# A cross-attention block and eight experts on one core: down weights scaled in fp32, x added in the VectorE pass, norm sums from the gate product, and the last expert laid anew

## The edit

The down weights are rounded and scaled in fp32 on GpSimd (wd2), so that their scales need no row of their own: the TensorE step that made it (rows2) and its ScalarE copy are gone, and the second product has fp32 operands. x is added by the VectorE pass that scales the product; GpSimd's separate sum is gone. For batches 0 and 1 the mean comes from a ninth column of the gate product and the sum of squares from ScalarE (square2), in place of VectorE's statistics. The place of a token is computed with the expert's number in the TensorE sum and one fewer small pass. The orders of all engines change, and some filler matmuls are gone. For the last expert, its hidden transposes stand between the halves of the expert before, and its high and low products go into two banks. Diff, cut; the two product orders ahead of this stretch are changed in like manner.

```diff
-        y1 = rows_w
+        qa2 = ints[:, :, 0:J * I].rearrange("p b (c i) -> p b c i", c=J)
+        wd2 = ints[:, :, J * I:J * I + 2 * K * I].bitcast(F32).rearrange("p b (c i) -> p b c i", c=K)
...
@@ -119,7 +121,7 @@
         q2r = sb("q2r", [P, B, 2 * J])
         q2g = sb("q2g", [P, B, J])
 
-        row = sb("row", [P, B, J, ROW])
...
         st2 = sb("st2", [P, B, J, 6])
         mv2 = sb("mv2", [P, B, J, 2])
         ve2 = sb("ve2", [P, B, J])
...
         YB = bk[3][:, 1, :]
-        XD = bk[1][:, 0, :]
+        YL, ZL = bk[0][:, 0, :], bk[0][:, 1, 0:D]
...
             def round2(b):
 
                 pool.wait_ge(quant2, b + 1)
-                nc.gpsimd.tensor_scalar(qb2[:, b], qf2[:, b], -ROUND, 1.0, ALU.add, ALU.mult).then_inc(rounded2, 1)
-
-            def residual(b):
-
-                pool.wait_ge(y1_ready, b + 1)
-                nc.gpsimd.tensor_tensor(row[:, b, :, 0:D], x[:, b], y1[:, b], ALU.add).then_inc(x1_ready, 1)
+                for k in range(K):
+                    nc.gpsimd.tensor_scalar(wd2[:, b, k], qf2[:, b, J + k], -ROUND, q2s[:, b, J + k:J + k + 1],
+                                            ALU.add, ALU.mult)
+                nc.gpsimd.tensor_scalar(qa2[:, b], qf2[:, b, 0:J], -ROUND, 1.0, ALU.add, ALU.mult).then_inc(rounded2, 1)
 
             def rstd2(b):
 
-                pool.wait_ge(var2_ready, b + 1)
+                if b < SUMMED:
+                    pool.wait_ge(square2_ready, b + 1)
+                    nc.gpsimd.tensor_scalar(ve2[:, b], ve2[:, b], 1.0 / D, LN_EPS, ALU.mult,
+                                            ALU.add).then_inc(guard3_ready, 1)
+                    pool.wait_ge(guard3_ready, b + 1)
+                    mean = row[:, b, :, ROW]
+                else:
+                    pool.wait_ge(var2_ready, b - SUMMED + 1)
+                    mean = nm2[:, b]
                 nc.gpsimd.tensor_tensor(row[:, b, :, RSTD], ve2[:, b], mhalf[:], ALU.pow).then_inc(rstd2_ready, 1)
                 pool.wait_ge(rstd2_ready, b + 1)
-                nc.gpsimd.tensor_tensor(row[:, b, :, SHIFT], nm2[:, b], row[:, b, :, RSTD],
+                nc.gpsimd.tensor_tensor(row[:, b, :, SHIFT], mean, row[:, b, :, RSTD],
                                         ALU.mult).then_inc(shift2_ready, 1)
 
             def scatter(b):
@@ -368,7 +378,7 @@
                     pool.wait_ge(consts, 7)
                 for j in range(J):
                     nc.gpsimd.indirect_dma_start(
-                        scratch, bass.IndirectOffsetOnAxis(ap=slot[:, b, j:j + 1], axis=0), row[:, b, j, :], None,
+                        scratch, bass.IndirectOffsetOnAxis(ap=slot[:, b, j:j + 1], axis=0), row[:, b, j, 0:ROW], None,
                         bounds_check=E * C - 1, oob_is_err=False).then_inc(rows_scattered, 16)
 
             pool.wait_ge(dve_consts, 1)
@@ -380,37 +390,33 @@
...
             round1(3, 0)
-            act_product(1)
             act_product(2)
             root_2(1)
             round2(0)
+            root_2(2)
             act_product(3)
-            root_2(2)
             root_2(3)
-            residual(0)
             round2(1)
             round2(2)
+            round2(3)
             rstd2(0)
-            round2(3)
-            residual(1)
-            residual(2)
             scatter(0)
-            residual(3)
             rstd2(1)
             rstd2(2)
+            rstd2(3)
             scatter(1)
-            rstd2(3)
             scatter(2)
             scatter(3)
 
...
                                                 bias=sh1[:, b, j:j + 1])
                 last.then_inc(xn_ready, 1)
 
+            def square2(b):
+
+                act.wait_ge(mean2_ready, b + 1)
+                for j in range(J):
+                    last = nc.scalar.activation(xn2[:, b, j], row[:, b, j, 0:D], ACT.Square,
+                                                bias=row[:, b, j, ROW:ROW + 1], accum_out=ve2[:, b, j:j + 1])
+                last.then_inc(square2_ready, 1)
+
             def norm2(b):
 
                 act.wait_ge(shift2_ready, b + 1)
@@ -506,16 +520,11 @@
                                                 scale=q2r[:, b, c:c + 1], bias=ROUND)
                 last.then_inc(quant2, 1)
 
-            def move_row2(b):
-
-                act.wait_ge(row2_ready, b + 1)
-                nc.scalar.activation(drow[:, b], bk[b][:, 1, 0:D], ACT.Copy).then_inc(row2_moved, 1)
-
             def move2(b):
 
                 act.wait_ge(t5_ready, b + 1)
...
+                nc.scalar.activation(wT2[:, b], bk[b][:, 1, 0:D], ACT.Copy).then_inc(moved2, 1)
 
             def move3(b):
 
...
             scale2(2)
+            quantise2(1)
             scale2(3)
-            quantise2(1)
+            move3(0)
             quantise2(2)
-            move3(0)
             move2(1)
             quantise2(3)
             move2(2)
-            move_row2(1)
-            move_row2(2)
-            move_row2(3)
+            square2(0)
+            move3(1)
+            move2(3)
             norm2(0)
-            move2(3)
-            move3(1)
             move3(2)
+            square2(1)
+            split_high(0)
             move3(3)
             norm2(1)
             norm2(2)
+            split_high(1)
             norm2(3)
-            split_high(0)
-            split_high(1)
-            nc.scalar.activation(unused[:], mhalf[:, 0:1], ACT.Gelu_apprx_tanh)
+            gelu_table()
             for e in range(NEAR):
                 near_rows(e)
...
             nc.vector.memset(powers[:, 1], 0.5)
             nc.vector.memset(mhalf[:], -0.5)
             nc.vector.memset(spread[:], 1.0 / D)
-            nc.vector.memset(wgc[:], 0.0).then_inc(wide_clear, 1)
+            nc.vector.memset(wgc[:, :, E:E + 1], -1.0 / D)
+            nc.vector.memset(wgc[:, :, E + 1:P], 0.0)
+            for e in range(E):
+                nc.vector.memset(expert_no[:, e:e + 1], float(e))
             nc.vector.memset(ones[:], 1.0).then_inc(dve_consts, 1)
 
...
-                dve.wait_ge(row2_moved, b + 1)
                 dve.wait_ge(dve_c, q2g_written[b])
                 for j in range(J):
-                    ins = nc.vector.scalar_tensor_tensor(out=y1[:, b, j], in0=bk[b][:, 0, j * D:(j + 1) * D],
-                                                         scalar=q2g[:, b, j:j + 1], in1=drow[:, b],
-                                                         op0=ALU.mult, op1=ALU.mult)
-                ins.then_inc(y1_ready, 1)
+                    ins = nc.vector.scalar_tensor_tensor(out=row[:, b, j, 0:D], in0=bk[b][:, 0, j * D:(j + 1) * D],
+                                                         scalar=q2g[:, b, j:j + 1], in1=x[:, b, j],
+                                                         op0=ALU.mult, op1=ALU.add)
+                ins.then_inc(x1_ready, 1)
 
             def stats2(b):
 
...
-                lg = bk[b][:, 1, 0:J * P].rearrange("p (j e) -> p j e", e=P)[:, :, 0:E]
+                wide = bk[b][:, 1, 0:J * P].rearrange("p (j e) -> p j e", e=P)
+                lg = wide[:, :, 0:E]
                 top = mark(nc.vector.tensor_reduce(lmax[:, b], lg, AX, ALU.max))
-                nc.vector.tensor_copy(row[:, b, :, LOGIT:ROW], lg)
+                nc.vector.tensor_copy(row[:, b, :, LOGIT:ROW + 1], wide[:, :, 0:E + 1]).then_inc(mean2_ready, 1)
                 dve.wait_ge(dve_c, top)
                 for j in range(J):
...
                                         ALU.is_equal).then_inc(onehot_ready, 1)
-                nc.vector.tensor_scalar(base[:, b], pmax[:, b], -float(C), float(C * E), ALU.mult, ALU.add)
+                nc.vector.tensor_scalar(base[:, b], pmax[:, b], -float(C), float(C * E + C), ALU.mult, ALU.add)
 
             def place(b):
 
@@ -774,11 +787,9 @@
                 link(nc.vector.tensor_tensor(locm[:, b], bk[b][:, 1, J * P:J * P + J * E].rearrange("p (j e) -> p j e", e=E),
                                              onehot[:, b], ALU.mult))
                 link(nc.vector.tensor_reduce(loc[:, b], locm[:, b], AX, ALU.add))
-                link(nc.vector.tensor_scalar(over[:, b], loc[:, b], float(C), DROPPED, ALU.is_ge, ALU.mult))
-                for j in range(J):
-                    ins = nc.vector.scalar_tensor_tensor(out=slot[:, b, j:j + 1], in0=loc[:, b, j:j + 1],
-                                                         scalar=base[:, b, j:j + 1], in1=over[:, b, j:j + 1],
-                                                         op0=ALU.add, op1=ALU.add)
+                link(nc.vector.tensor_tensor(over[:, b], loc[:, b], base[:, b], ALU.is_ge))
+                ins = nc.vector.scalar_tensor_tensor(out=slot[:, b], in0=over[:, b], scalar=DROPPED, in1=loc[:, b],
+                                                     op0=ALU.mult, op1=ALU.add)
                 ins.then_inc(slot_ready, 1)
 
             def slot_onehot(b):
...
             down_amax(3)
+            gate_up(3)
+            scales2(1)
             amax2(3)
             expert_out(0)
```

(207 more changed lines are left out.)

34 lines of the change are left out of this document (16 added, 18 removed).

## What the kernel has to compute

```python
def _smooth_quant_linear(x, w):
    s = jnp.sqrt(jnp.maximum(amax_x, EPS) / jnp.maximum(amax_w, EPS))
    xs, ws = x / s, w * s
    x_q = jnp.clip(jnp.round(xs / x_scale), -QMAX, QMAX)   # x_scale: row amax / 127
    w_q = jnp.clip(jnp.round(ws / w_scale), -QMAX, QMAX)
    return x_q @ w_q.T * x_scale * w_scale.T

def _expert_forward(xe, guw, dw):
    gate, up = jnp.split(_smooth_quant_linear(xe, guw), 2, axis=-1)
    return _smooth_quant_linear(jax.nn.silu(gate) * up, dw)

x = x + tanh(g_xattn) * vmap(_expert_forward)(layernorm(x), gate_up, down)
h = layernorm(x)                    # 1024 tokens
logits = h @ w_gate                 # argmax picks one of 8 experts
# place of a token in its expert: running count; over 128 is dropped
h1 = gelu(einsum('ecd,edf->ecf', dispatched, w1))      # F = 1024
x = x + tanh(g_ffn) * (gate_prob * einsum('ecf,efd->ecd', h1, w2))
```

## The kernel as it stood

| What | Value |
| --- | --- |
| median time | 134.75 us |
| time of the profiled execution | 133.97 us |
| span of its profile | 132.2 us |
| granted TensorE clock, mean | 0.984 |
| PE busy | 109.4 us (83%) |
| DVE busy | 93.8 us (71%) |
| ACT busy | 76.9 us (58%) |
| POOL busy | 51.0 us (39%) |

### Its profile

How to read it: one execution, slowest core, us unless ns; L and a number is a source line. 1 busy time by engine, 2 the same in 40 slices (tenths; PEclk the granted TensorE clock), 3 DMA queues, 4 the chain that set the end, 5 groups by cost and what they waited for, 6 DMA issues and landing times.

```text
span 132.2 us, 1943 instructions
## 1 busy us (share of the span) xinstructions
PE 109.4 (83%) x613; PEld 77.7 (59%) x613; DVE 93.8 (71%) x257; ACT 76.9 (58%) x154; POOL 51.0 (39%) x86
## 2 busy tenths in 40 slices
PE   1979876996569877879679999999999999999640
PEld 0477645974339446856434684857667685948520
DVE  2769897599899899998193739677786767666620
ACT  1456879997869811518932759492745638191300
POOL 7446655458883669687700002020201102020202
PEclk9999998699999999999999999999999999999998
DMA  4999999998192033572249999999810001010001
GB/s 105 365 289 257 255 348 388 342 383 292 46 290 80 5 108 131 136 307 83 77 137 293 387 392 353 381 362 392 295 40 0 33 0 40 0 40 0 32 15 40
DMA packets 16714, 24.85 MB, mean 188 GB/s; under 512 B 1352, under 2 KB 14665, under 8 KB 15680
## 3 DMA queue, kind: packets, MB, share of 16 engines
q1 hardware_dynamic: 14848, 21.60, 49.1%
q0 software_dynamic: 768, 2.08, 4.4%
q10 hardware_dynamic: 1088, 1.05, 2.4%
HBM read 20.50 MB, written 4.28 MB: 187 GB/s over the span
## 4 chain that ended last, share of the span: by engine, by line
PE 51%; DVE 20%; ACT 9%; POOL 7%; issue 4%; DMA 4%; POOLq 1%; SPq 1%; DVEq 0%
PE bk L1104 21%; PE bk L1127 11%; PE bk L1129 6%; PE bk L1116 5%; DMA x<-in_x 4%; ACT w2p L538 3%; DVE rows_w L736 2%; DVE am L723 2%; POOL slot_rows L370 2%; DVE am L670 2%; POOL sc L320 2%; DVE onehot L766 1%; DVE q2s L725 1%; ACT wide_a L466 1%; PE bk L982 1%
## 5 line engine op out<-in xcount | busy, mean ns | idle before, releaser
L427 POOL DMA_INDIRECT out<-scrow,gr x8 | 7.8, 975 | 56.2 <-DVE scrow L893 56.2
L1127 PE MATMUL bk<-w2p,hh 128*128 128x512 f32 x64 | 25.8, 442 | 1.1 <-DVE hl L808 1.1
L1104 PE MATMUL bk<-w_sb,rows_w 128*128 128x512 f32 x48 | 22.2, 595 | 2.1 <-ACT rows_w L528 2.1
L620 ACT ACTIVATE hh<-bk 128x512 fp32r<-128x512 f32 x16 | 8.7, 594 | 18.1 <-PE bk L1116 18.1
L799 DVE TENSOR_TENSOR w2p<-w_sb,w2p 128x1024 fp32r<-128x1024 f32 x12 | 14.1, 1221 | 6.0 <-ACT w2p L538 3.1
L1129 PE MATMUL bk<-w2p,hl 128*128 128x256 f32 x64 | 18.0, 281 | 0.0
L1127 PEld LDWEIGHTS bk<-w2p,hh 128*128 128x128 f32 x64 | 12.0, 188 | 5.5 <-issue 1.7
L1104 PEld LDWEIGHTS bk<-w_sb,rows_w 128*128 128x128 f32 x48 | 8.4, 191 | 9.6 <-issue 7.2
L611 ACT ACTIVATE wide_a<-bk 128x512 f32<-128x512 f32 x16 | 9.5, 598 | 6.8 <-PE bk L1104 6.7
L1129 PEld LDWEIGHTS bk<-w2p,hl 128*128 128x128 f32 x64 | 12.1, 189 | 1.7 <-issue 1.7
L808 DVE TENSOR_TENSOR hl<-bk,hh 128x512 fp32r<-128x512 f32 x16 | 10.3, 684 | 3.2 <-ACT hh L620 3.1
(11 more groups left out here) (147 smaller groups left out, 234.3 us busy)
## 6 DMA issues: line engine op xcount, KB each, us to landing
w_sb<-in_w SPq DMA_DIRECT2D x12, 1024.0 KB, 5.8
slot_rows<-empty SPq DMA_DIRECT2D x1, 1068.0 KB, 12.3
cw<-in_ctx_gu ACTq DMA_DIRECT2D x4, 256.0 KB, 5.1
x<-in_x SPq DMA_DIRECT2D x4, 256.0 KB, 4.8
cw<-in_w SPq DMA_DIRECT2D x1, 1024.0 KB, 5.4
out<-row SPq DMA_DIRECT2D x4, 256.0 KB
x<-in_w SPq DMA_DIRECT2D x1, 1024.0 KB
wide_a<-in_w SPq DMA_DIRECT2D x1, 1024.0 KB, 6.0
```

Source lines behind the costliest of these rows:

```text
L620: nc.scalar.activation(hh[:, e % 2, 4 * m:4 * m + 4].rearrange("p n c -> p (n c)"), HT[:, m, :], ACT.Copy).then_inc(hhigh_ready, 1)
L1104: ins = nc.tensor.matmul(HB[e % 2][:, m, :], xgT[:, e % B, k], wv[:, k, m * 512:(m + 1) * 512], start=(k == 0), stop=(k == K - 1))
L1127: nc.tensor.matmul(YB, hh[:, e % 2, n], w2p[:, e % 2, n].rearrange("p a d -> p (a d)"), start=(n == 0), stop=False)
```

## Measured

The kernel now needs 3.9% less time.

| What | Before | After |
| --- | --- | --- |
| median time | 134.53 us | 128.95 us |
| ratio, with its 95% interval | | 0.9607 [0.9569, 0.9644] |
| time of the profiled execution | 133.97 us | 129.0 us |
| span of its profile | 132.2 us | 127.3 us |
| PE busy | 109.4 us (83%) | 108.5 us (85%) |

A forecast was written before the change was run, and what follows sets the result against it. Experts run back to back on TensorE, so time lies before their start, held by ScalarE then VectorE's chain, and in the last expert: 1.4 + 2.3 + 1.7 = 5.4 us, giving 129.3 us, range 126.5 to 132.5 us.

The forecast's parts named there:

- ScalarE's order: Before the experts: moving ScalarE's second-weight splits into earlier gaps starts them about 1.4 us earlier, until the dispatch products bind.
- VectorE's shorter chain: VectorE's chain of choices before the dispatch products: of roughly 4 us taken off, 2.3 us counted on the path.
- the last expert: At the end: TensorE's wait and one VectorE pass go, a 0.45 us half transpose is exposed; about 1.7 us less.
- the statistics of two batches: In VectorE's chain: taking them off saves half of 3.0 us and the small passes behind them.
- The separate sum: In each batch's chain before dispatch: the change takes the separate sum of 1.28 us out.
- The clock: First stage or dispatch: clock halves some 8 us, squares delay norms; 6 us or more, about 136 us; slower chance 0.05.

## Looking back

### Why the prediction was right, and what in it was not

The forecast was 129.3 us, from three terms: 1.4 us for ScalarE's order, 2.3 us for VectorE's shorter chain, 1.7 us for the last expert. Measured were 128.95 us. The main cause is the pass that adds x while it scales the second product. With x put back on GpSimd and everything else of the change kept, the kernel took 134.97 us where the changed kernel took 128.09 and the kernel before 134.44 us on the same chip: without this pass nothing of the gain is left. The 6.9 us by the medians, or 5.8 us between two executions with the full clock at the first expert, are what the pass is worth among the new orders, which are laid for it. They are not a share that adds to the other terms. What the pass alone would give in the kernel before was not run, and neither was the new order of GpSimd, which also takes the norm of batch 3 out from behind two scatter issues.

- **ScalarE's order, forecast 1.4 us: right.** ScalarE split the weights of two experts after its last norm, and the copy that releases the first expert stood behind. With the splits alone moved in the kernel before, it took 132.31 instead of 133.72 us, and ScalarE then waited for the dispatch products.
- **VectorE's chain, forecast 2.3 us: too small by 0.9 us, and the parts wrong.** The two terms ahead of the experts, 1.4 and 2.3 us, forecast a start 3.7 us earlier; it came 4.56 us earlier. The failed step is the one that counted the statistics of two batches, taken from VectorE's chain, as part of the relief. With those statistics put back on VectorE and all else of the change kept, the kernel took 126.74 us (125.75 to 127.76), against 127.2 to 129.1 us for the change whole, so moving them carried none of the gain. The tables of busy time suggest why. Between 45 and 56 us VectorE was busy 10.65 of 11 us before; with the change it is 9.11 us, TensorE 10.98 us and ScalarE, which has the squares in their place, 10.64 us. With the statistics back on VectorE these are 10.17, 9.93 and 8.57 us. Which engine sets the start was not tested apart from this.
- **The separate sum, forecast as 1.28 us in each batch's chain: mis-sized.** Before, batch 3's product was ready at 48.99 us and its sum at 53.30 us, since GpSimd had two scatter issues ahead of it; after, the sum was there at 48.91 us. That is 4.4 us for a pass of 1.29 us. The timeline of before held both the wait and the issues, but the forecast read only the mean of the pass. It held a second cost too: a one-hot pass of VectorE, 0.17 to 0.42 us long for the other batches, took 1.89 us and ended with that sum. With x back on GpSimd even ahead of the scatter, x1 of batch 3 came at 54.08 us, because TensorE transposes one batch's x1 before it starts the next batch's product, so that the sums add up over the batches. That series belongs to the new order of TensorE.
- **The last expert, forecast 1.7 us: right.** In two traces with the near rows copied at 61.63 and 61.61 us and the clock full, the last VectorE pass ended at 121.39 us with the new tail and at 123.09 us with the old one: 1.70 us. With the old tail alone, and no fillers, the times (129.08 to 129.31 us, and 131.99 and 132.29 us) mixed this with the clock.
- **The clock, a term left out of the sum and named as the way to the other side.** In the changed kernel's first trace the granted clock fell to 0.50 of full, 1.2 GHz, from about 62.5 to 65.5 us, after pauses of 1.53 us before the last dispatch and 2.23 us before the first expert. In another execution of the same program it stayed at 1.00; the two took 129.0 and 127.24 us. With fillers in both pauses four executions lay between 125.96 and 127.47 us, and with fillers and the old tail four between 128.94 and 129.24 us, none of them on the slower level, where six of eight lay without fillers. So the danger was rightly named, but it costs 1.8 us in some of the executions, not 6 or more. The Trainium skill, in "TensorE: Matmul & The Clock Gate", section "What's actually happening", says that the throttled state is the default and activity releases it. The rows agree in direction: the lower clock follows the pauses, and with fillers in them it stayed at 1.00 there.

That the total came out within 0.4 us rests on two errors that cancel: the earlier start was worth 0.9 us more than forecast, and the lower clock took 1.6 us back at the first expert, whose first 12 products took 7.01 instead of 5.42 us. On executions without the fall the kernel takes 127.2 us.

GpSimd took 1.27 us to add x to 128x512 values; VectorE's two passes scale and add the same in 0.88 us. The Trainium skill, in "GPSIMD Engine Reference", section "Engine selection", sends elementwise adds to VectorE, as about twice as fast for two inputs. The traces agree in direction, with 1.4 times, but that ratio is the smaller part: the pass cost VectorE 479 instead of 472 ns, and what it saved was a hop to a busy engine.

### What to carry to other kernels

A small pass on a second engine costs the wait in that engine's queue and the place it takes in a series of batches, not its own length: read when its input was ready and when its output was, batch by batch. Work taken off an engine buys nothing if its new place is as full; here the norm sums moved from VectorE to ScalarE could have stayed. To price one pass of a change, put it back alone, and say in whose order it was priced: here it cost more in the new order of TensorE than its place in the old one shows. When a chain is shortened, look for the pauses that it opens on TensorE just ahead of dense work, and time enough executions to see both levels of the clock.

### What the runs showed of the hardware that was not expected

One program ran at two levels, 127.2 and 129.0 us, by whether the granted clock fell at the first expert. The pauses in the records were alike in both traces (1.53 and 1.56 us, then 2.23 and 2.28 us), so their length alone does not settle it.

Small passes of VectorE stretched while GpSimd added x. In the kernel before, the one-hot pass took 1.89 us (51.45 to 53.34 us) beside the sum that ended at 53.30 us, and 0.17 us at 57.32 us. In the same kernel a pass over 128x4 values took 1.10 instead of 0.17 us, to 39.13 us, beside a sum that ended at 39.10 us. With x put back on GpSimd in the changed kernel it happened again: a pass over 128x2 values took 1.05 instead of 0.16 us and ended at 45.89 us, with a sum that ended at 45.87 us. In the changed kernel, which has no such sums, the longest stretch of a pass that small between 30 and 59 us is 0.56 us for one of 0.24 us. Why some passes stretch and others do not was not tested.

In the kernel after, TensorE's records of the dispatch stage end earlier than what depends on them begins. The last positions matmul of batch 3 ends at 54.91 us in the records, but VectorE, idle, began at 56.73 us; the last dispatch product is 2.00 us long and starts at 58.28 us, but ScalarE, idle, began at 61.80 us:

```profile
56.73 0.17 DVE L787 TENSOR_TENSOR locm<-bk,onehot 128x16 f32<-128x16 f32 x1 [2.06 <-remote]
```

The second lag, some 1.5 us, is also there in the execution without the fall of the clock (58.06 + 2.00 against 61.63 us), and the first, 2.10 us of idle VectorE, too. With the statistics back on VectorE both are gone (0.28 us, and 60.88 against 60.91 us). The ends of matmuls are modelled in this profile, so TensorE may really be later than the records show. What holds it up there wasn't found.
